# VectorE adds D*u for the second channel block of a selective scan, channel means taken block by block, copies in the channel attention reordered

### Which function is being tuned?

```python
def ss2d(x, g, in_proj_w, cw, cb, xp_w, dtp_w, dtp_b, A_log, Ds, og, ob, op_w):
    ...                                     # z: gate; xc: 3x3 depthwise conv, silu
    u = cross_scan(xc, g)                   # rows or columns, forward or backward
    ...                                     # delta, dA, dBu from products with u
    def step(h, inp):
        a, bu, c = inp
        h = a * h + bu
        return (h, jnp.einsum('bdn,bn->bd', h, c))
    h0 = jnp.zeros((B, D, N), dtype=u.dtype)
    _, ys = jax.lax.scan(step, h0, (dA, dBu, Cs))
    y = jnp.transpose(ys, (1, 2, 0)) + Ds[None, :, None] * u
    y = cross_merge(y, g, H, W)
    y = layernorm(jnp.transpose(y, (0, 2, 1)), og, ob).reshape(B, H, W, D)
    return jnp.einsum('bhwe,ce->bhwc', y * z, op_w)

# second layer: a layernorm over all 256 channels, then four scans
xn = layernorm(jnp.transpose(x.reshape(B, C, L), (0, 2, 1)), ln_g, ln_b)
...
ys = [ss2d(chunks[g], g + 1, ...) for g in range(4)]

# third layer, channel attention
attn = jnp.einsum('bnhi,bnhj->bhij', q, k) * scale
attn = jnp.clip(attn, -50.0, 50.0)
attn = jax.nn.softmax(attn, axis=-1)
attn = jnp.where(jnp.isnan(attn), 1.0 / hd, attn)
out = jnp.einsum('bhij,bnhj->bhin', attn, v)
...
x = x + _L0_conv_ref(_gn(x), ...)
x = x + _L1_conv_ref(_gn(x), ...)
x = x + _L2_conv_ref(_gn(x), ...)
x = x + _L3_conv_ref(_gn(x), ...)
```

### What does the change do?

The product with the scaled centring matrix is gone, and with it the matrix; VectorE writes `D*u + scan` of block 1 into `U` right after the multiplication by C, as it did for block 0, and the centring product of block 1 reads `U`. The first centring product of block 0 is issued ahead of the two C products of block 1. The product for the channel means waits for each block of channels by itself. In the channel attention, `AOK` is copied after the maximum, and the copies of `PAT_1` and `WE_1` stand one multiplication earlier in VectorE's list.

```diff
     "pool_setup":
-        "kst ones wc0 wc1 wcl0 wcl1 cds psum0 xs pooled hb",
+        "kst ones wc0 wc1 wcl0 wcl1 psum0 xs pooled hb",
...
-        CDS = sb("CDS", [P, P])
...
-            e.tensor_scalar(CDS[:, :], mat("center64"), col("Ds", 1), None, ALU.mult).then_inc(*pool_s.step("cds"))
...
+            def summed(cc):
+                e.wait_ge(*dve_b.at(f"hc{cc}_1"))
+                e.scalar_tensor_tensor(out=U[:, cc, :], in0=U[:, cc, :], scalar=col("Ds", cc), in1=PS[:, 2 * cc, :],
+                                       op0=ALU.mult, op1=ALU.add).then_inc(*dve_b.step(f"y{cc}"))
...
             scan(0)
-            e.wait_ge(*dve_b.at("hc0_1"))
-            e.scalar_tensor_tensor(out=U[:, 0, :], in0=U[:, 0, :], scalar=col("Ds", 0), in1=PS[:, 0, :],
-                                   op0=ALU.mult, op1=ALU.add).then_inc(*dve_b.step("y0"))
+            summed(0)
...
             scan(1)
+            summed(1)
...
             e.tensor_scalar(AB[:, :, :], S, SCALE, 50.0, ALU.mult, ALU.min).then_inc(*dve_d.step("ab"))
-            e.tensor_copy(AOK[:, :, :], S).then_inc(*dve_d.step("aok"))
...
             e.tensor_reduce(AMX[:, :], AB[:, :, :], AX.X, ALU.max, negate=True).then_inc(*dve_d.step("amax"))
+            e.tensor_copy(AOK[:, :, :], S).then_inc(*dve_d.step("aok"))
...
-            def rows_scaled(half):
+            def rows_scaled(half, chunks=range(CC)):
                 e.wait_ge(*pe_d.at(f"R{half}"))
-                for cc in range(CC):
+                for cc in chunks:
                     e.tensor_tensor(G2[:, cc, hs(half)], G2[:, cc, hs(half)], bank(f"R{half}")[:, :], ALU.mult).then_inc(*dve_d.step(f"g2r_{cc}_{half}"))
 
-            rows_scaled(0)
+            rows_scaled(0, (0,))
             evacuate(PAT[:, 1, :], "PAT_1", "pat_1")
-            rows_scaled(1)
+            rows_scaled(0, (1,))
+            rows_scaled(1, (0,))
             evacuate(WE[:, 1, :], "WE_1", "we_1")
+            rows_scaled(1, (1,))
...
                 s = take(f"mean{half}", dve_c.at(f"t1_{half}"))
-                e.wait_ge(*dve_c.at(f"g1_1_{half}"))
-                product(s, lambda cc: mat("mean256"), G1, half).then_inc(*pe_c.step(f"mean{half}"))
+                for cc in range(CC):
+                    e.wait_ge(*dve_c.at(f"g1_{cc}_{half}"))
+                    mm = product(s, lambda cc: mat("mean256"), G1, half, (cc,))
+                mm.then_inc(*pe_c.step(f"mean{half}"))
...
-            def centred_inputs(half):
-                s = take(f"yc1_{half}", dve_b.at(f"yn1_{half}"), act_b.at(f"ysq1_{half}"))
-                for gi in range(2):
-                    at = slice(64 * gi, 64 * gi + 64)
-                    e.matmul(s[at, :], CDS[at, at], in_scan_order(gi, U[:, 1, :], half), start=True, stop=False)
-
             def centred(cc, half):
-                e.wait_ge(*dve_b.at("hc1_1" if cc else "y0"))
-                s = bank(f"yc1_{half}") if cc else take(f"yc0_{half}", dve_b.at(f"yn0_{half}"), act_b.at(f"ysq0_{half}"))
+                e.wait_ge(*dve_b.at(f"y{cc}"))
+                s = take(f"yc{cc}_{half}", dve_b.at(f"yn{cc}_{half}"), act_b.at(f"ysq{cc}_{half}"))
                 for gi in range(2):
                     at = slice(64 * gi, 64 * gi + 64)
-                    mm = e.matmul(s[at, :], mat("center64")[at, at], in_scan_order(gi, PS[:, 2, :] if cc else U[:, 0, :], half),
-                                  start=(cc == 0), stop=True)
+                    mm = e.matmul(s[at, :], mat("center64")[at, at], in_scan_order(gi, U[:, cc, :], half), start=True, stop=True)
                 mm.then_inc(*pe_b.step(f"yc{cc}_{half}"))
...
             by_group(1, "B", XB, "ub")
+            centred(0, 0)
             by_group(1, "C", XC, "hc")
-            e.wait_ge(*pool_s.at("cds"))
-            centred(0, 0)
             centred(0, 1)
-            centred_inputs(0)
             variance(0, 0)
             variance(0, 1)
-            centred_inputs(1)
             centred(1, 0)
             centred(1, 1)
```

More of the change, by code:

```diff
@@ L48 @@
     "pe_scan":
-        "fc1 v0_0 v0_1 B0_0 B0_1 fc2 C0_0 C0_1 v1_0 v1_1 B1_0 B1_1 C1_0 C1_1 yc0_0 yc0_1 yv0_0 yv0_1 yc1_0 yc1_1 yv1_0 "
+        "fc1 v0_0 v0_1 B0_0 B0_1 fc2 C0_0 C0_1 v1_0 v1_1 B1_0 B1_1 yc0_0 C1_0 C1_1 yc0_1 yv0_0 yv0_1 yc1_0 yc1_1 yv1_0 "
         "op0_0 yv1_1 op0_1 op1_0 op1_1 sums0 sums1 proj1_0_0 proj1_1_0 proj1_0_1 proj1_1_1",
@@ L700, in _ @@
                 e.tensor_tensor(WCL[at, :, gi], WC[at, :, gi], WCH[at, :, gi], ALU.subtract).then_inc(*pool_s.step(f"wcl{gi}"))
-            e.wait_ge(mats_loaded, 16)
-            e.wait_ge(first_loaded, 16)
+            e.wait_ge(*act_a.at("p0_7"))
             e.wait_ge(*pool_s.at("wcl1"))
-            e.tensor_scalar(CDS[:, :], mat("center64"), col("Ds", 1), None, ALU.mult).then_inc(*pool_s.step("cds"))
-            e.wait_ge(*act_a.at("p0_7"))
-            e.wait_ge(*pool_s.at("cds"))
             e.tensor_tensor(PSUM[:, :, :], PROB[:, 0:4, :], PROB[:, 4:8, :], ALU.add).then_inc(*pool_s.step("psum0"))
@@ L1524, in _, with centred @@
             convolve(1, 1)
-            def centred_inputs(half):
-                s = take(f"yc1_{half}", dve_b.at(f"yn1_{half}"), act_b.at(f"ysq1_{half}"))
+            def centred(cc, half):
+                e.wait_ge(*dve_b.at(f"y{cc}"))
+                s = take(f"yc{cc}_{half}", dve_b.at(f"yn{cc}_{half}"), act_b.at(f"ysq{cc}_{half}"))
                 for gi in range(2):
                     at = slice(64 * gi, 64 * gi + 64)
-                    e.matmul(s[at, :], CDS[at, at], in_scan_order(gi, U[:, 1, :], half), start=True, stop=False)
-            def centred(cc, half):
-                e.wait_ge(*dve_b.at("hc1_1" if cc else "y0"))
-                s = bank(f"yc1_{half}") if cc else take(f"yc0_{half}", dve_b.at(f"yn0_{half}"), act_b.at(f"ysq0_{half}"))
-                for gi in range(2):
-                    at = slice(64 * gi, 64 * gi + 64)
-                    mm = e.matmul(s[at, :], mat("center64")[at, at], in_scan_order(gi, PS[:, 2, :] if cc else U[:, 0, :], half),
-                                  start=(cc == 0), stop=True)
+                    mm = e.matmul(s[at, :], mat("center64")[at, at], in_scan_order(gi, U[:, cc, :], half), start=True, stop=True)
                 mm.then_inc(*pe_b.step(f"yc{cc}_{half}"))
```

### What did one profiled run look like?

One profiled execution on the slowest core, in us unless ns is written; L12 is line 12 of the kernel. 1 busy time (PEld: TensorE's weight loads), 2 busy tenths in 40 slices (PEclk: granted clock), 3 DMA queues, 4 the chain that ended last, 5 costly groups with the idle time before them and its releaser, 6 DMA issues.

```text
span 234.5 us, 2724 instructions; the slowest of 8 cores (211.7 to 234.5 us)
## 1 busy us (share of the span) xinstructions
PE 220.8 (94%) x977; PEld 104.0 (44%) x977; DVE 135.2 (58%) x266; ACT 111.1 (47%) x214; POOL 35.8 (15%) x28
## 2 busy tenths in 40 slices
PE   7499989999999999999999999999999987998894
PEld 2188546752232345454433432332335674643341
DVE  3440767885733335489606569436365736369992
ACT  2203344674877234669398683454743512034600
POOL 3008063698003000000000000001800000000000
PEclk9888888888888888876888888888888998888688
DMA  6999150500000000000000000000000000000002
GB/s 152 307 350 304 76 134 17 118 5 4 1 3 0 0 0 0 0 0 3 0 0 3 0 0 0 0 1 0 4 0 0 0 0 3 0 0 0 0 3 89
DMA packets 4042, 9.25 MB, mean 39 GB/s; under 512 B 893, under 2 KB 2173, under 8 KB 3646
## 3 DMA queue, kind: packets, MB, share of 16 engines
q1 hardware_dynamic: 3774, 8.56, 12.3%
q0 software_dynamic: 256, 0.52, 1.0%
HBM read 6.96 MB, written 0.52 MB: 32 GB/s over the span
## 4 chain that ended last, share of the span: by engine, by line
PE 80%; DVE 9%; DMA 4%; ACT 3%; issue 2%; SPq 0%; DVEq 0%; ACTq 0%
PE PSB L1253 15%; PE PSB L1695 6%; PE PSB L1496 5%; PE PSB L1487 4%; PE PSB L1388 4%; PE PSB L1235 4%; PE PSB L1268 4%; PE PSB L1327 3%; PE PSB L1377 3%; PE PSB L1362 3%; PE PSB L1539 3%; DMA X<-in_x 2%; PE PSB L1404 2%; PE PSB L1619 2%; PE PSB L1465 2%; PE PSB L1478 2%
## 5 line engine op out<-in xcount | busy, mean ns | idle before, releaser
L1235 PE MATMUL PSB<-WARM 128*128 128x512 f16 x84 | 26.2, 470 | 1.5 <-DVE EPS L728 1.5
L824 DVE TENSOR_REDUCE NEGMAX<-PSB 128x2 f32<-128x512 f32 x32 | 20.3, 682 | 5.0 <-PE PSB L1362 4.8
L427 ACT ACTIVATE BIG<-PSB 128x512 f32<-128x512 f32 x32 | 17.5, 597 | 6.2 <-PE PSB L1377 6.0
L719 POOL MEMSET BIG<- 128x5780 f32 x1 | 4.9, 4914 | 87.6 <-PE PSB L1551 87.6
L1235 PEld LDWEIGHTS PSB<-WARM 128*128 128x128 f16 x84 | 9.5, 120 | 14.5 <-issue 11.7
L1362 PE MATMUL PSB<-KST,QST 96*128 96x256 f16 x64 | 12.7, 305 | 1.2 <-DMA QST<-QL 0.7
L1695 PE MATMUL PSB<-BIG,WDS 128*128 128x512 f32 x22 | 12.9, 758 | 0.8 <-ACT WDS L643 0.8
L1377 PE MATMUL PSB<-QST,KST 98*128 98x512 f16 x32 | 12.8, 435 | 0.4 <-ACT BIG L427 0.3
L1362 PEld LDWEIGHTS PSB<-KST,QST 96*128 96x128 f16 x64 | 6.3, 106 | 10.7 <-issue 4.7
L504 ACT ACTIVATE BIG<-PSB,SQUARE 64x512 f32<-64x512 f32 x8 | 7.2, 903 | 6.1 <-PE PSB L1487 6.0
L1388 PE MATMUL PSB<-BIG,VT 128*32 128x512 f32 x64 | 10.1, 705 | 0.0
(11 more groups left out here) (259 smaller groups left out, 404.3 us busy)
## 6 DMA issues: line engine op xcount, KB each, us to landing
WIDE<-in_wide SPq DMA_DIRECT2D x1, 1536.0 KB
BIG<-in_cw SPq DMA_DIRECT2D x1, 1152.0 KB, 12.3
X<-in_x SPq DMA_DIRECT2D x4, 256.0 KB, 4.6
WDS<-in_wds SPq DMA_DIRECT2D x1, 1024.0 KB, 9.1
QST<-QH SPq DMA_DIRECT2D x16, 64.0 KB, 2.1
SQUARE<-in_square SPq DMA_DIRECT2D x1, 556.5 KB
WKV<-in_wkv SPq DMA_DIRECT2D x1, 512.0 KB, 10.5
QST<-QL POOLq DMA_DIRECT2D x8, 64.0 KB, 2.2
```

What stands on the lines that cost most here:

```text
L427: e.activation(PROB[:, 8 * u + n, :], bank(f"st{u}_{n}")[:, :], ACT.Exp).then_inc(*act_a.step(f"p{u}_{n}"))
L824: e.tensor_reduce(NEGMAX[:, u, 2 * n:2 * n + 2], bank(f"s{u}_{n}")[:, :].rearrange("p (t k) -> p t k", t=2), AX.X, ALU.max, negate=True).t ...
L1235: e.matmul(PSB[k][:, :], WARM[:, 0:P], WARM[:, :], start=True, stop=True)
```

### What were the times without the change?

| | us |
|---|---|
| device time, median of 3 runs | 214.65 (214.5 to 215.17) |
| span of the profiled execution, slowest core (core 3), granted clock 0.819 | 234.5 |
| span of core 5 in that execution, granted clock 0.940 | 215.0 |
| span of core 1, the fastest, granted clock 0.955 | 211.7 |
| TensorE busy on core 3 | 220.8 (94%) |
| VectorE busy on core 3 | 135.2 (58%) |
| ScalarE busy on core 3 | 111.1 (47%) |
| chain that ended last on core 3: TensorE, VectorE, ScalarE | 80%, 9%, 3% |

### What was predicted before the run?

The prediction took TensorE to bound both places where the change acts first: 214.65 us less 0.5 (means) and 1.7 (scan) gives 212.45 us, stated as 212.6 us for possible losses at later joins, range 211.6 to 213.7 us.

### Faster or slower?

Change in run time: -1.0%.

| | before | after |
|---|---|---|
| device time, median of 11 runs each, us | 214.65 (213.64 to 215.78) | 212.60 (211.31 to 213.85) |
| ratio after to before, 95% interval | | 0.9895 (0.987 to 0.9919) |
| span of core 5 in the profiled execution, us | 215.0 | 210.4 |
| first group norm piece to the end of the second layer, core 5, us | 73.01 | 70.66 |

The changed kernel is faster by 1.05%, which on 214.65 us is 2.25 us (1.7 to 2.8). So the change is measured on the stage of the last row, in which the granted clock was 1.00 on core 5 in both.

What follows compares the result with a forecast made beforehand.

Steps and rivals of the forecast that it cites:

- the sum of the prediction: Whole kernel: 214.65 us less 0.5 us for the means and 1.7 us for the scan, giving 212.45 us.
- scan term: Block 1's centring products: start moves from 134.30 to 132.6 us, now awaiting VectorE's sum; 1.7 us saved.
- the 0.15 us that it added for losses: Later joins between the engines: some saving may be lost, so 212.6 us was forecast instead of 212.45 us.
- Means, 0.5 us: First half's group norm: TensorE waits for the first block alone and starts the channel means about 0.5 us earlier.
- Nothing behind the products gives the gain back: Variances, output projections and second projection hang on the centring products and should keep the scan's 1.7 us.
- The centring product ahead of C only brings block 0's variances forward: Scan: the reorder only makes block 0's variances earlier; C is wanted at 129.97 us, later than it comes.
- The copies in the attention, under 0.1 us: Attention: moving PAT_1's copy gains nothing, VectorE already waiting 0.19 us; WE_1's copy and AOK under 0.1 us.
- The way to end slower: Behind the scan: TensorE's pause or altered load brings the 0.81 clock, ending near 216.5 us; chance of slower 0.05.

Runs made afterwards that it cites:

- means' change alone: The kernel before, with only the channel means' product waiting for each block of channels by itself: stage 72.58 us against 73.01 us before.
- attention's part: The kernel before, with only AOK copied after the maximum and the PAT_1 and WE_1 copies one multiplication earlier: stage 73.05 us against 73.01 us.
- scan's part alone: The changed kernel with means and attention as before, keeping the dropped scaled products, block 1's VectorE sum and centring ahead of C: stage 71.14 us.

### Why was the prediction right, and where its terms were off?

Measured: 212.60 us against a predicted 212.6 us (range 211.6 to 213.7), a ratio to before of 0.9895 (0.987 to 0.9919). The main cause is that TensorE lost eight passes of 0.43 us, 3.44 us in all, in the one stretch of the scan where its list was the last thing to be ready. Putting eight such passes back into the changed kernel lengthened the stage up to the end of the second layer from 70.66 to 72.88 us and took the gain away (ratio to before 1.0039, 0.9992 to 1.0085). The second cause is the channel means, which TensorE starts 0.46 us earlier. That forecast and median agree to the digit is partly luck: the sum of the prediction was 212.45 us, its scan term was 0.2 us too small, and the 0.15 us that it added for losses were not lost.

1. *Means, 0.5 us.* The prediction said that waiting for one block of channels and not for two starts TensorE one group norm piece of 0.48 us earlier, and that everything behind follows. With this part alone the means started 0.69 us and not 1.15 us after the first piece, and the stage took 72.58 us and not 73.01 us, 0.45 us less as the mean over all cores at clock 1.00. Right.

2. *Scan, 1.7 us.* The prediction was that the start of block 1's centring products moves from "TensorE is free" to "VectorE's sum is done", from 134.30 to 132.6 us. The mechanism is right: the changed kernel's TensorE idles 1.15 us and is released by the sum, which takes 1.28 us; leaving out the sum made the stage 1.19 us shorter. The size was off: this part alone was worth 1.88 us, and in the changed kernel 1.89 us (2.35 less the 0.46 us of the means). The mis-sized term is the old start, 134.30 us. It was read from the chain's merged rows, which gave four passes of the scaled product 1.43 us. Four passes take 1.72 us (4 x 0.43). The block's products ended at 138.15 us before, and the same eight passes take 3.63 us where they run by themselves, so they had really begun near 134.52 us. That 0.22 us, less 0.03 us by which the sum came later than the 132.6 us forecast, is the whole miss. A second size was off and cost nothing: TensorE was to be free near 130.9 us and to wait about 1.7 us, and it waited 1.15 us. The 0.22 us above are part of that. Another 0.32 us are the price of putting a centring product ahead of C, which the prediction left out: with both C products first again the wait was 1.47 us.

3. *Nothing behind the products gives the gain back.* Right: the last centring product and the end of the layer both moved by 2.35 us. The 0.15 us that the prediction kept back for later joins between the engines were not needed. 2.35 us off 214.65 us would be 212.3 us, inside what the ratio's interval allows (211.9 to 212.9 us).

4. *The centring product ahead of C only brings block 0's variances forward.* That it is worth nothing was right: with the C products first again the stage took 70.68 us and not 70.66 us. The reason was wrong. The variances of block 0 started 44.84 us after the first group norm piece in the changed kernel and 44.54 us with the C products first, so the move makes them 0.30 us later; the wait for the sum hides that. With eight passes put back TensorE did not pause, and the stage was 0.30 us longer than with the means' change alone, which fits this cost, though no run changed the order alone there.

5. *The copies in the attention, under 0.1 us.* Right: with them alone, the third layer took 32.54 to 32.55 us at full clock, and with the attention untouched 32.55 to 32.56 us. The copy of `PAT_1` waited for TensorE before (0.19 us) and waits longer for it now (0.60 us). `AOK`'s chain of three small operations now stands behind the maximum, and from the first clipping step to the scaled probabilities it is 1.90 us (174.60 to 176.50 us), as before (175.49 to 177.38 us, 1.89 us).

6. *The way to end slower: the pause brings the lower clock forward.* It did not. With the pause, all eight cores kept a granted clock of 1.00, the level of 2.4 GHz, from 155 us up to 190 us. The kernel before showed 0.81 from about 170 us on, on the four cores that had 1.00 until then. Stretches of core 5, two of the kernel before and one of the changed kernel (stretch and length, us; busy time and count of TensorE, its weight loads, VectorE, ScalarE and GpSimd; the granted clock; DMA share and GB/s):

```profile
157.00:170.00 13.00, 11.96 (x69) 8.01 (x68) 8.30 (x35) 5.27 (x16) 0.00 (x0) 1.00 0.00 0
171.00:190.00 19.00, 16.88 (x154) 10.67 (x153) 9.20 (x27) 3.59 (x12) 0.00 (x0) 0.81 0.00 1
```

```profile
171.00:190.00 19.00, 16.78 (x161) 10.20 (x161) 11.95 (x33) 4.79 (x16) 0.00 (x0) 1.00 0.00 1
```

But that is no credit to the change either. The changed kernel without the sum had 0.81 from about 168 us on, on four cores and not on the other four; the kernel with only the attention's part had it on six of eight. Nor does the pause keep the clock up: with the scan's part alone, which has the pause, cores 4 and 5 had 0.81 from 171 to 190 us and cores 6 and 7 had 1.00. What that clock does to the third layer is measured: 35.0 to 35.2 us with 0.81 from about 170 us on, 32.55 us at 1.00. The timed difference of 2.25 us has no room for those 2.6 us beside the 2.35 us of the stage. And the kernel before can do without the lower clock too: beside the run with eight passes put back it was timed again, and in its six executions of 212.35 to 215.34 us the mean granted clock of the cores was 0.966 to 0.992, as in the changed kernel's eleven; the cores that fell to 0.81 only from about 170 us on had 0.940 to 0.955. The Trainium skill ("TensorE: Matmul & The Clock Gate", Part 1) describes a limiter that takes a die to 13/16 of the clock once three of its cores run dense matmuls. The level agrees with the 0.81 here. That three busy cores suffice does not hold in these traces: in the changed kernel all eight cores kept TensorE busy for 94 to 95% of the stretch from 40 to 190 us at 1.00. Nor was it always a whole die: in the kernel before, cores 2 and 3 had 0.81 from 40 to 80 us while cores 0 and 1 had 1.00. The measurement decides.

### What carries over to other kernels?

Moving work from the engine that bounds a stretch to one that waits is worth the removed time only until the other engine's new operation becomes the last to be ready; work out both ready times and take the later. Take passes by their own cost (0.43 us here) and not from a merged chain, whose borders between overlapping products can be off by 0.2 us. A copy that already waits for its producer gains nothing by standing earlier in its list.

### What did the runs show of the hardware?

- *A short fall of the clock behind a long run of small products.* In the kernel before, TensorE ran twelve passes of 64 x 64 products without a break, twice. On core 4 the granted clock then fell from 1.00 to 0.50 (1.2 GHz) for 3.4 us, right behind the second run. The timeline of TensorE on that core, and then its stretches, with columns as above:

```profile
130.17 1.91 PE L1532 MATMUL PSB<-BIG,CDS 64*64 64x512 f32 x4
131.08 4.44 PE L1539 MATMUL PSB<-BIG,MAT 64*64 64x512 f32 x8
135.45 1.54 PE L1546 MATMUL PSB<-BIG,MAT 128*128 128x512 f32 x2
```

```profile
130.10:135.90 5.80, 5.80 (x14) 1.38 (x14) 2.92 (x4) 2.79 (x6) 0.00 (x0) 1.00 0.00 0
136.00:139.40 3.40, 3.40 (x6) 1.34 (x5) 0.66 (x1) 1.47 (x3) 0.00 (x0) 0.50 0.00 0
139.40:145.00 5.60, 5.60 (x16) 1.83 (x16) 4.66 (x8) 3.11 (x5) 0.31 (x1) 1.00 0.00 1
```

  TensorE was busy throughout, and the stage took 74.70 us on that core, 1.69 us more than on its neighbours. The four kernels that keep twelve such passes together (before, means' part, attention's part, eight passes put back) show this fall on 8 of 28 cores, each time behind such a run; the four in which no more than eight stand together show it on 0 of 28. Cores at 0.81 throughout the stage are left out of both counts. The changed kernel without the sum does not pause there either and shows none on eight cores, so it does not take the pause to spare them. It fits that dropping the scaled products also spares some cores 1.7 us, but no run isolated it, and its share of the 2.25 us stays open. The Trainium skill ("TensorE: Matmul & The Clock Gate", Part 1) says that the clock follows how busy the engine has been and that its two states are 1.2 and 2.4 GHz. The two levels agree with these rows, but the engine was fully busy in them ahead of the fall (5.80 us of 5.80 us), so that a busy engine keeps the upper one does not hold here, and the measurement decides.

- *Two 64 x 64 products side by side were not faster.* The centring products of the two halves of the partitions use different quarters of the array, and the first of their records start together (two at 134.17 to 134.18 us), but eight passes took 3.63 us (134.17 us, L1534), about 0.45 us each, the price of a full 128 x 128 pass (sixteen took 7.11 us for the means, 0.44 us each). The Trainium skill ("TensorEngine Tiling (Array Packing)", Theoretical Speedup) gives up to 2x for dimensions of 64 or less. This trace shows none of it for float32 operands read in scan order, and the measurement decides.
